# Expert weights: fp16 halves cut from the loaded weights and turned by DMA, in place of a reorder, a turn on TensorE and a copy out

**Trace summary.** How to read it: one execution, slowest core, us unless ns; L and a number is a source line. 1 busy time by engine, 2 the same in 40 slices (tenths; PEclk the granted TensorE clock), 3 DMA queues, 4 the chain that set the end, 5 groups by cost and what they waited for, 6 DMA issues and landing times. The chain is left out here.

```text
span 2605.3 us, 59585 instructions
## 1 busy us (share of the span) xinstructions
PE 2463.5 (95%) x23988; PEld 1541.3 (59%) x23988; DVE 1761.7 (68%) x3205; ACT 1201.7 (46%) x2037; POOL 1798.6 (69%) x1483
## 2 busy tenths in 40 slices
PE   5999999999999999999999999999987788899998
PEld 3666666666666666666666666666544122366665
DVE  5766666666666666666666666666666899766665
ACT  3343343344434334443434344343346788556665
POOL 5877777877777777777777777777511688565553
PEclk8999999999999999999999999999999899999999
DMA  7899989989999898999999999999840000021221
GB/s 207 178 183 184 185 180 174 194 173 187 179 187 179 177 193 171 187 179 185 182 188 183 177 189 178 183 183 188 172 99 1 21 1 1 14 74 55 60 59 43
DMA packets 1061619, 373.42 MB, mean 143 GB/s; under 512 B 983936, under 2 KB 1031680, under 8 KB 1061216
## 3 DMA queue, kind: packets, MB, share of 16 engines
q1 hardware_dynamic: 1061344, 369.61, 70.1%
HBM read 122.02 MB, written 4.19 MB: 48 GB/s over the span
## 5 line engine op out<-in xcount | busy, mean ns | idle before, releaser
L570 PE MATMUL psum<-yN,hT 128*128 128x384 f16 (+1 forms) x3328 | 838.2, 327 | 10.4 <-DMA lT<-xT 6.5
L571 PE MATMUL psum<-yN,lT 128*128 128x192 f16 (+1 forms) x3328 | 815.9, 246 | 0.0
L553 PE MATMUL psum<-yT,Q 128*128 128x512 f16 (+2 forms) x4096 | 744.8, 334 | 0.0
L553 PEld LDWEIGHTS psum<-yT,Q 128*128 128x128 f16 x4096 | 377.2, 97 | 374.3 <-issue 87.7
L509 POOL TENSOR_TENSOR pl<-prob,ph 128x1601 f16<-128x1601 f32 x128 | 414.3, 3237 | 222.5 <-DVE ph L852 222.5
L843 DVE TENSOR_REDUCE mx<-psum 128x1 f32<-128x801 f32 (+1 forms) x512 | 500.5, 988 | 88.9 <-PE psum L553 83.7
L509 POOL TENSOR_TENSOR xT<-xT 128x1601 f16<-128x1601 f32 x128 | 413.5, 3231 | 175.4 <-DVE xT L852 130.0
L570 PEld LDWEIGHTS psum<-yN,hT 128*128 128x128 f16 (+1 forms) x3328 | 325.7, 98 | 219.4 <-issue 13.6
L730 ACT ACTIVATE xT<-psum,nb 128x1601 f32<-128x1601 f32 x128 | 204.4, 1597 | 509.8 <-DVE nb L845 505.6
L730 ACT ACTIVATE prob<-psum,nb 128x1601 f32<-128x1601 f32 x128 | 204.4, 1597 | 508.6 <-DVE nb L845 504.4
L571 PEld LDWEIGHTS psum<-yN,lT 128*128 128x128 f16 (+1 forms) x3328 | 326.3, 98 | 6.2
(11 more groups left out here) (195 smaller groups left out, 3348.3 us busy)
## 6 DMA issues: line engine op xcount, KB each, us to landing
stage<-in_ctxN SPq DMA_DIRECT2D x96, 384.0 KB
wnat<-in_WF SPq DMA_DIRECT2D x31, 512.0 KB, 4.2
stage<-in_ctxT SPq DMA_DIRECT2D x32, 400.5 KB
stage<-in_ctxT SPq DMA_DIRECT2D x64, 200.2 KB
stage<-in_ctxT SPq DMA_DIRECT2D x32, 400.0 KB
stage<-in_ctxT SPq DMA_DIRECT2D x64, 200.0 KB
OT<-Oh SPq DMA_TRANSPOSE x256, 2.8
Q<-in_WkS SPq DMA_DIRECT2D x8, 256.0 KB, 7.6
```

What stands on the lines that cost most here:

```text
L553: ins = pe.matmul(psS[:, lo:hi], Q[p % 2][:, q, b, tt * P:(tt + 1) * P], yT[b][:, y, lo:hi], start=False, stop=(n == 3))
L570: pe.matmul(psO[:, 0:2 * CTX], hT[G % 2][0:k, n, :], yN[b][0:k, n, :], start=(n == 0), stop=False)
L571: ins = pe.matmul(psO[:, 0:CTX], lT[G % 2][0:k, n, :], yN[b][0:k, n, 0:CTX], start=False, stop=(n == JN - 1))
```

**Old kernel.**

| | us |
|---|---|
| median of 3 runs | 2602.94 |
| lowest, highest run | 2600.12, 2607.39 |
| span of the profiled execution | 2605.3 |
| TensorE busy in it | 2463.5 |
| VectorE busy | 1761.7 |
| ScalarE busy | 1201.7 |
| GpSimd busy | 1798.6 |
| first mix to the last (experts' block) | 2280.57 to 2590.15 |

**Reference program.**

```python
h = relu(einsum('bsh,oh->bso', x, gW1) + gb1)
gate = einsum('bsh,eh->bse', h, gW2) + gb2
g = gate.mean(axis=1)
W1 = einsum('be,eoi->boi', g, eW1);  b1 = g @ eb1      # eW1: 8 x 1024 x 256
W2 = einsum('be,eoi->boi', g, eW2);  b2 = g @ eb2      # eW2: 8 x 256 x 1024
y = relu(einsum('bsi,boi->bso', x, W1) + b1[:, None, :])
y = einsum('bsi,boi->bso', y, W2) + b2[:, None, :]
```

**Modification.** The reorder in fp32, the turn on TensorE and the copy out are gone. GpSimd makes the fp16 halves directly from the loaded weights, in 2 casts and 2 subtractions of 512 elements a partition; the reorder is in how they read (`cut`, now a function of the room). SyncE then turns each half with one DMA transpose of 8 tiles of 128 x 128 fp16 (`turn`), and the mixes take the result `W16`. Stage 0 is cut and turned in the gate block already, in `Q0`; stages with an even number use that space, those with an odd number new buffers. The buffers of stage st are free when both pairs of stage st - 2 are mixed, which SyncE now waits for ahead of the two transposes, and the load of stage st + 2 stands behind them.

```diff
+    def cut(self, pool, wnat, st):
+        nat = wnat.rearrange("p e (w h a) -> p h w e a", h=2, a=4)
+        hi, lo = (v.rearrange("p (h w e a) -> p h w e a", h=2, e=E, a=4) for v in self.nat16[st % 2])
+        for h in range(2):
+            pool.tensor_copy(hi[:, h], nat[:, h]).then_inc(self.nat_hi, 1)
+        for h in range(2):
+            pool.wait_ge(self.nat_hi, 2 * st + h + 1)
+            pool.tensor_tensor(lo[:, h], nat[:, h], hi[:, h], ALU.subtract).then_inc(self.nat_lo, 1)
+
+    def turn(self, sp, st):
+        sp.wait_ge(self.nat_lo, 2 * st + 2)
+        for to, cut in zip(self.W16[st % 2], self.nat16[st % 2]):
+            sp.dma_start_transpose(to, cut).then_inc(self.w_turned[st % 2], 16)
...
             sp.wait_ge(gate_in, 16 * 7)
+            sp.wait_ge(ln.turned, 6)
+            room.turn(sp, 0)
...
-            first_columns(pool, wnat0, room.wcol[0], room.col_made)
+            room.cut(pool, wnat0, 0)
...
-                for j in range(2):
-                    cut(pool, 0, j)
...
-                turn_weights(pe, 0, 0)
                 pe.wait_ge(wide, 2)
...
-                turn_weights(pe, 0, 1)
-
-            @block.scalar
-            def _(act):
-                for j in range(2):
-                    keep_rows(act, 0, j)
...
         def _(sp):
-            for st in range(2, NST):
-                sp.wait_ge(col_made, 8 * (st - 1))
-                load_natural(sp, st)
+            load_natural(sp, 2)
+            for st in range(1, NST):
+                if st >= 2:
+                    for m in mixed:
+                        sp.wait_ge(m, 4 * (st - 1))
+                room.turn(sp, st)
+                if st + 2 < NST:
+                    load_natural(sp, st + 2)
...
-            make_columns(pool, 1)
-            for st in range(NST):
-                for j in range(2 if st else 0):
-                    cut(pool, st, j)
-                if st + 2 < NST:
-                    make_columns(pool, st + 2)
+            for st in range(1, NST):
+                pool.wait_ge(wnat_in[st % 2], 16 * ((st + 1) // 2))
+                if st >= 2:
+                    pool.wait_ge(w_turned[st % 2], 32 * (st // 2))
+                room.cut(pool, wnat[st % 2][:, :, :], st)
...
-                pe.wait_ge(lo_cut, 2 * st + v // 2 + 1)
+                pe.wait_ge(w_turned[st % 2], 32 * (st // 2 + 1))
...
                         mix(st, v)
-                        if v % 2 == 0 and st + 1 < NST:
-                            turn_weights(pe, st + 1, v // 2)
...
                         keep_mixed(st, v)
-                        if v % 2 == 0 and st + 1 < NST:
-                            keep_rows(act, st + 1, v // 2)
```

More of the change, by code:

```diff
@@ L162, in __init__ @@
         self.eb2r = full[:, 1024:1024 + C]
-        self.wnat_in, self.col_made = sem("wnat_first"), sem("col_made")
-        self.wcol = [full[:, 2048 + 1024 * n:3072 + 1024 * n].rearrange("p (u n) -> p u n", u=8) for n in range(2)]
+        self.wnat_in, self.nat_hi, self.nat_lo = sem("wnat_first"), sem("nat_hi"), sem("nat_lo")
+        half = Q0[:, :, :, :].rearrange("p s b n -> p (s b n)")
+        self.nat16 = [[half[:, 4096 + 1024 * h:5120 + 1024 * h] for h in range(2)]]
+        self.W16 = [[half[:, 6144 + 1024 * h:7168 + 1024 * h].rearrange("p (u n) -> p u n", u=8) for h in range(2)]]
+        self.w_turned = [sem(f"w_turned{n}") for n in range(2)]
+    def cut(self, pool, wnat, st):
[10 more added lines that the diff above has]
+            sp.dma_start_transpose(to, cut).then_inc(self.w_turned[st % 2], 16)
 class StateSpaceWeights:
@@ L1618, in _ @@
             hidden(3)
[L1621 to L1624, removed]
 def experts(nc, a, out, sem, tensor_in, psum, X, ident, nhalf, xT, room):
@@ L1633, in experts @@
         wnat = [sb(f"wnat{n}", [P, E, P]) for n in range(2)]
[L1634 to L1637, removed]
         hT = room.hT
@@ L1647, in experts @@
         wnat_in = [sem(f"wnat_in{n}") for n in range(2)]
[L1648 to L1652, removed]
+        W16, w_turned = room.W16, room.w_turned
+        room.nat16.append([sb(f"nat16_{h}", [P, 8 * P], F16)[:, :] for h in range(2)])
+        W16.append([sb(f"W16_{h}", [P, 8, P], F16)[:, :, :] for h in range(2)])
         w_small = sem("ff_w_small")
@@ L1668, in load_natural @@
             sp.dma_start(wnat[st % 2][:, :, :], src).then_inc(wnat_in[st % 2], 16)
[L1670 to L1706, removed]
         hpre_all = sb("hpre", [P, 2, 512])
@@ L1817, in mix @@
                 n = 4 * st + v
-                pe.wait_ge(lo_cut, 2 * st + v // 2 + 1)
-                steps = [(h, w, g) for h in range(2) for w, g in ((whi, 0), (whi, 1), (wlo, 0))]
+                pe.wait_ge(w_turned[st % 2], 32 * (st // 2 + 1))
+                steps = [(h, w, g) for h in range(2) for w, g in ((0, 0), (0, 1), (1, 0))]
                 def step(i, pair):
@@ L1824, in step @@
                         r = slice(32 * q, 32 * q + 32)
-                        ins = pe.matmul(bank(psum, q)[:, 256 * h:256 * h + 256], w[st % 2][r, 2 * v + h, :],
+                        ins = pe.matmul(bank(psum, q)[:, 256 * h:256 * h + 256], W16[st % 2][w][r, 4 * h + v, :],
                                         Gbd[g][r, :, :].rearrange("p t a -> p (t a)"),
-                                        start=(w is whi and g == 0), stop=(w is wlo))
+                                        start=(w == g == 0), stop=(w == 1))
                     if i == 5:
```

**Outcome.** The edit saved 0.57% of the run time.

| | before | after |
|---|---|---|
| median, us (4 runs each) | 2605.16 | 2587.79 |
| lowest to highest | 2600.12 to 2611.28 | 2584.78 to 2592.88 |
| ratio after to before | | 0.9943, 95% interval 0.9929 to 0.9957 |
| span of the profiled execution | 2605.3 | 2591.1 |

The change makes the kernel 0.57% faster: 14.8 us by the ratio (0.0057 x 2602), where 19.1 us or 0.73% was forecast. The two medians of four runs alone differ by more, 17.4 us.

What follows compares the result with a forecast made beforehand. TensorE's stream and the mix, copy, next mix cycle were taken to alternate as limits. Gains 17.2 - 1.0 + 1.4 + 0.3 + 1.2 = 19.1 us, off a median of 2602.94, gave 2583.8 us; range 2577 to 2594.

Steps and rivals of the forecast that it cites:

- The copy cycle takes over: Experts' steps: with turns hidden, mix, copy, next mix sets 2.03 and 2.20 us; the main forecast, chance 0.72.
- The even half: Even halves of the experts' block: k = 2, 4, 6 gain 1.0 us, k = 0 0.2, k = 7 loses 0.15; 1.05 together.
- The loss at k = 7: Last step of an even half: pair 1 waits for VectorE's copy and pushes the q back; loss 0.15 us.
- The odd half: Odd halves of the experts' block: k = 2 gains 0.43 us, k = 4 and 6 0.49 each; 1.4 together.
- k = 4 and 6: Odd-half steps: without the turn 2.90 falls to 2.41 us, still above 2.03, so the whole 0.49 each is gained.
- Half 0: First half of the experts: turns mostly in VectorE's shadow; gain 0.3 us, bounds 0 and 2.4.
- the rival of the smaller gain: First halves late (slow cut, longer 1.2 GHz) or transposes' traffic lengthens copies: 6 to 13 us left, 2590 to 2597; chance 0.14.
- The gate's second block: Block ahead of the experts: stage 0's cuts and turns leave it, SyncE's bias loads then end it; gain 1.2 us.
- The transposes are hidden with 3.9 us to spare: SyncE's transposes between stages: 5.9 us from trigger to second landing, in a window of about 9.8 us.
- the rival of the late transposes: Mixes of k = 0 and k = 4 wait for transposes, one lateness lengthening each half; slower or nothing, chance 0.10.
- GpSimd's cuts: Casts and subtractions of each stage: 3.6 to 5.9 us, taken as 4, under a stage's 9 us.
- the 0.4 of half 15: Last odd half: 1.0 us comes off the odd half's 1.4, since k = 4 and 6 turn no next stage there.

Runs made afterwards that it cites:

- one wait less: Changed kernel with the wait for the turned weights only ahead of a stage's first mix, not all four: 2581.34 us, ratio 0.9922 to the kernel before.
- the mended start: Changed kernel with three of six gate bias loads issued by ScalarE and 16 small matmuls keeping TensorE busy until the first mix: 2585.85 us, ratio 0.9940.

**Why the prediction was right, and where the rest went.**

Right was the direction, the mechanism and the range: 2583.8 us was forecast, 2577 to 2594 was the range, and 2587.79 came. Point by point:

- **The copy cycle takes over.** 2.03 and 2.20 were read off before; 2.04 and 2.20 came, and idle work in the waits cost nothing but in half 2. Shown.
- **The even half** was to gain 1.05 and gained 1.00, 17.53 us. The loss at k = 7 came as put: 2.79 in place of 2.65.
- **The odd half** was to gain 1.41 and gained 1.29. The term mis-sized is k = 4 and 6: 2.46 came, not 2.41. In the kernel before the two turns together hold the stream from 2389.46 to the start of apply1:

```profile
2390.48 0.24 PE L1858 MATMUL psum<-eb1s,Gexp 96*32 96x128 f16 x4
```

  That is 1.02 us. I took off the 0.49 up to the start of the second turn. But the turn that stays, with the mix just ahead of it, now holds the stream for 0.58 (2385.49 - 2384.91) where it had held it for 0.53, so only 0.44 goes. A period gained 2.29, not 2.45: 1.1 us less in seven periods.
- **Half 0** was to gain 0.3. It took 20.88 and 20.77 us against 20.61, a loss of 0.2 to 0.3. The clock did stay at 1.2 GHz for longer (6.1 and 5.4 us after the first mix against 3.6), as the rival of the smaller gain had it, but the length does not follow it: with 4.4 us the run with one wait less took 21.01, and with 4.5 us the run with the transposes 4.2 us later took 19.66. VectorE sets the pace there, and its rows of the gate and the biases grew from 7.83 us to 8.80 and 8.47. The forecast had put them at their old length. Why they grow was not tested; the two lines above show one of them beside GpSimd's new cuts.
- **The gate's second block** was to gain 1.2. From its first work to the first mix it took 5.54 us after; before, 6.2 (2274.4 to 2280.63). So 0.7. The step that failed is what follows the end of the block: I took the end of SyncE's last issue plus GpSimd's 0.3 to the next work; behind SyncE it is 0.77. That SyncE's issues end the block is shown: with half of them on ScalarE it took 3.84 us.
- **The stalls without a releaser** were no term of the sum. Counted as excess over clean steps in halves 1 to 14, the kernel before has 0.95 us of them (half 1, k = 2), the changed one 2.3 and 2.7: 1.4 to 1.7 less gain.
- **The transposes are hidden with 3.9 us to spare.** Moving them 4.2 us cost nothing measurable, moving them 6.3 us cost 65. Shown, and the estimate of 5.9 us from the trigger to the landing held: in the changed kernel it takes 5.3 us from the end of the mix to the second landing (the median of 30; 4.5 to 7.5), and the mix starts at least 3.7 us after that landing. What the rival of the late transposes left out is the clock. Whether one lateness a half is the right charge, as it had it, is not tested: the moved trigger hangs on the stage just before, and so each stage paid.
- **GpSimd's cuts** take 2 x 0.61 + 2 x 1.16 = 3.5 us a stage outside half 0, the lower bound, though they read in runs of 4 elements.

In the experts' part 290.6 - 275.6 = 15.0 us were gained, where the same terms (19.1 less the 1.2 of the block and the 0.4 of half 15) had 17.5. Half 0 is 0.6 of the difference, the periods 1.1, the stalls 1.4; half 2 gave back 0.6, since its bias rows had made its steps longer than those of other even halves (1.6 gained).

That 0.6 of half 2 was luck: no term of the sum stood for it, and it offsets a part of what the other terms missed.

**What to carry to other kernels.**

Work taken off a busy engine is worth what stands above the next cycle, step by step; read that cycle where the trace already waits for it, and put idle work into the waits to prove it. A transfer that replaces work costs nothing while its trigger lies far enough ahead of its use; measure how far by moving the trigger, because behind the edge a lateness can be paid at each stage and can take the clock down as well. Before a difference of a few us is explained, look at the part of the program that did not change: here its end lay anywhere within 11 us from one profile to the next.

**What the runs showed of the hardware.**

- A fourth semaphore ahead of an even mix lengthened a step bound by the copies from 2.20 to 2.35 us. Taking the third away did not shorten the cycle: the two steps went from 2.04 and 2.20 to 1.94 and 2.29.
- TensorE stops for 0.2 to 1.1 us at single steps with no releaser. The sum in halves 1 to 14 went from almost nothing (one wait less) to 3.5 us (the mended start). The steps are largely the same in two profiles of one program and others in another program; the stalls occur without the transposes too. The Trainium skill ("Runtime: NRT & Kernel Launch", Instruction fetch mechanics) says that each engine refills its instruction memory in blocks through a DMA queue of its own, mostly hidden. That would fit stalls that hang on the place in the program, but no run here shows it, and what ends them stays open.
- Eight 128x128 fp16 tiles land 3.4 us after the issue of one transpose, 13 after 4.4, the latter with the DMA engines at a share of 0.92.
- In an otherwise full TensorE the clock fell to 1.2 GHz about a microsecond after waits of 1.20 and 2.28 us in one odd half (mean 0.86). It did not in the even half just behind, which has a wait of 2.35, nor in the changed kernel, whose even halves have 16.1 us of work in 17.5.
- VectorE and GpSimd at work together in half 0: a row of 32 x 2048 fp16 took 2.18 us beside two subtractions, which took 3.25 in place of 2.3, and 1.28 beside two casts, which took 2.19 in place of 1.17.
